# Local attention of a fused block: keys added in threes on VectorE, residual and bias as matrix products

**Profile.** How to read it: one execution, slowest core, us unless ns; L and a number is a source line. 1 busy time by engine, 2 the same in 40 slices (tenths; PEclk the granted TensorE clock), 3 DMA queues, 4 the chain that set the end, 5 groups by cost and what they waited for, 6 DMA issues and landing times.

```text
span 1561.6 us, 32222 instructions
## 1 busy us (share of the span) xinstructions
PE 1398.8 (90%) x10386; PEld 1268.1 (81%) x10386; DVE 1159.5 (74%) x2564; ACT 914.8 (59%) x2521; POOL 459.9 (29%) x614
## 2 busy tenths in 40 slices
PE   7898999987899999958607999999999999999997
PEld 4566666666798888847507999999999999999997
DVE  0487777896688788737546888888888888888875
ACT  2333333332466666635416777787787777777875
POOL 2256656674000000005770232222222212222222
PEclk9899999998899999979857999999999999999998
DMA  4302110100111111125556677776777776777773
GB/s 143 96 21 85 35 35 25 38 21 21 35 36 33 33 36 33 27 65 165 169 174 225 214 202 232 233 211 208 237 230 206 225 248 196 230 225 226 207 222 73
DMA packets 146598, 209.96 MB, mean 134 GB/s; under 512 B 24142, under 2 KB 115996, under 8 KB 146396
## 3 DMA queue, kind: packets, MB, share of 16 engines
q1 hardware_dynamic: 132012, 188.88, 37.0%
q0 software_dynamic: 14448, 19.35, 7.4%
HBM read 170.20 MB, written 37.98 MB: 133 GB/s over the span
## 4 chain that ended last, share of the span: by engine, by line
PE 72%; DVE 8%; DMA 4%; issue 4%; SPq 4%; POOL 4%; ACT 2%; POOLq 0%; DVEq 0%; ACTq 0%
PE bank L968 30%; PE bank L996 14%; PE bank L672 6%; PE bank L684 5%; PE bank L656 3%; POOL xs_d L1430 3%; SPq L521 2%; DMA a_d<-mem 2%; PE bank L694 2%; PE bank L778 2%; PE bank L798 1%; SPq L514 1%; PE bank L757 1%; PE bank L960 1%; PE bank L696 1%
## 5 line engine op out<-in xcount | busy, mean ns | idle before, releaser
L968 PE MATMUL bank<-xmh,w12h 128*128 128x256 f32 (+1 forms) x1344 | 379.1, 282 | 1.4 <-DVE xml L1880 1.4
L968 PE MATMUL bank<-xmh,w12l 128*128 128x256 f32 (+1 forms) x1344 | 379.4, 282 | 0.0
L968 PE MATMUL bank<-xml,w12h 128*128 128x256 f32 (+1 forms) x1344 | 379.3, 282 | 0.0
L968 PEld LDWEIGHTS bank<-xmh,w12h 128*128 128x128 f32 x1344 | 259.0, 193 | 1.8 <-DVE xml L1880 1.8
L968 PEld LDWEIGHTS bank<-xml,w12h 128*128 128x128 f32 x1344 | 258.9, 193 | 0.0
L968 PEld LDWEIGHTS bank<-xmh,w12l 128*128 128x128 f32 x1344 | 258.9, 193 | 0.0
L1455 POOL DMA_INDIRECT out_rows<-mem,idm x77 | 123.9, 1609 | 442.1 <-ACT mem L1310 389.7
L1277 ACT ACTIVATE mem<-bank,mem 128x256 f32<-128x256 f32 (+1 forms) x336 | 152.9, 455 | 159.5 <-issue 105.8
L1880 DVE TENSOR_TENSOR w12l<-w,w12h 128x512 fp32r<-128x512 f32 x336 | 218.1, 690 | 28.0 <-ACT w12h L1297 28.0
L1904 DVE SCALAR_TENSOR_TENSOR mem<-bank,mem 128x256 f32<-128x256 f32 (+1 forms) x336 | 154.1, 458 | 109.9 <-ACT mem L1277 109.9
L1297 ACT CAST w12h<-w 128x512 fp32r<-128x512 f32 x336 | 191.7, 623 | 34.0 <-DMA w<-in_w 34.0
(11 more groups left out here) (216 smaller groups left out, 2792.9 us busy)
## 6 DMA issues: line engine op xcount, KB each, us to landing
w<-in_w SPq DMA_DIRECT2D x84, 1024.0 KB, 6.9
w3s<-in_w SPq DMA_DIRECT2D x42, 1024.0 KB, 6.5
mem<-xs_d SPq DMA_DIRECT2D x35, 258.0 KB, 3.1
mem<-in_xp SPq DMA_DIRECT2D x19, 384.0 KB
mem<-in_b SPq DMA_DIRECT2D x42, 128.0 KB
us_d<-mem SPq DMA_DIRECT2D x35, 128.0 KB, 2.4
mem<-us_d SPq DMA_DIRECT2D x32, 140.0 KB
mem<-a_d SPq DMA_DIRECT2D x35, 128.0 KB, 2.9
```

What stands on the lines that cost most here:

```text
L968: last = pe.matmul(ps, w[c], x[c], start=(q == 0), stop=(q == len(parts) - 1))
```

**Timings so far.**

| | before |
|---|---|
| time, median of 3 (lowest to highest) | 1573.16 us (1572.38 to 1575.41) |
| profiled execution: time, span | 1563.43 us, 1561.6 us |
| busy PE, DVE, ACT, POOL over the span | 90%, 74%, 59%, 29% |
| first stage, 160 to 200 us: busy PE, DVE, ACT, POOL | 36.49, 29.70, 14.62, 24.57 us of 40 |
| the same, 320 to 360 us | 31.50, 37.22, 12.77, 24.73 us of 40 |

**Task.**

```python
h = tok(x)                         # patches @ W_lin + b, class token, positions: (64, 37, 256)
h = concat([h, txt], axis=1)       # (64, 69, 256)
h = h + attn(layernorm(h))         # local attention
h = h + ffn(layernorm(h))          # full attention, then a mixture of 8 experts, 2 of them per token
def attn(x):                       # windows of 4 positions, stride 2, 16 heads of 16
    xw = x[:, idx]; q, k, v = split(xw @ w_qkv)
    p = softmax(q k^T * 256**-0.5) # within the window
    o = (p v) @ w_out + b_out      # per window
    return zeros.at[:, idx].add(o) # a position lies in up to two windows
```

**Patch.** VectorE adds keys 3 to 5 to keys 0 to 2 after the weighted values, and `gather` adds three keys instead of six. `l_project` adds the residual, as a product of the identity with `h_sb`, and the bias, as two F32R products of a high and a low part; ScalarE copies the sum back to `h_sb`, and VectorE's `l_ready` only takes the statistics, one step later. Two tiles share a bank in the transposes, the gather and the projection, and are copied out by one instruction; embeddings from the ninth on use one bank. `turns` comes ahead of `gather` in a step. The padding rows are sent when the counts are there, and the second slot's `load_w12` comes after the first slot's `load_x` and `load_down`.

```diff
+def embed_bank(n):
+    return n % 2 if n < 8 else 0
...
+        bout_h, bout_l = (sb(f"bout_{n}", [1, D], F32R) for n in "hl")
+        cnt_r = sb("cnt_r", [1, 3, 128], F32R)
...
-            sp.wait_ge(d_exp, 1)
+            sp.wait_ge(d_pad, 1)
             for e in range(E):
...
+            sp.wait_ge(d_exp, 1)
             load_w12(0, 0)
-            load_w12(1, 1)
...
                 if isinstance(j, int) and j < 2:
+                    if j == 1:
+                        load_w12(j, s)
                     load_x(j, s, R)
                     load_down(j, s)
...
+            psX2, psV, psL = ([bank[n][:, q * D:(q + 1) * D] for q in range(2)] for n in (2, 3, 1))
...
-            def embed(n, j=0):
+            def embed(n):
                 s = n % 2
+                ps = psE[embed_bank(n)]
                 pe.wait_ge(a_xin[s], (n // 2 + 1) * 32)
-                need(pe, a_h0, n - 1)
-                if j >= 3:
-                    pe.wait_ge(l_h1, 2 * (j - 3) + s + 1)
+                need(pe, a_h0, n if n > 8 else n - 1)
...
+            def turns(*pair):
+                need(pe, a_xnT, pair[0])
+                for a in pair:
+                    pe.wait_ge(a_xn, a + 1)
+                    transposes(psX2[a % 2], xn[a % 2]).then_inc(a_tr, 1)
...
+            def gather(j):
                 pe.wait_ge(w_av, j + 1)
+                need(pe, l_oT, j)
+                for q in range(2):
+                    for c in range(KC):
+                        for k in range(KV6 // 2):
+                            last = pe.matmul(psV[q][:, c * 128:(c + 1) * 128], wval[:, q, k, c * 128:(c + 1) * 128],
+                                             ident[:], start=(k == 0), stop=(k == KV6 // 2 - 1))
                 last.then_inc(l_tr, 1)
...
+            def l_project(j):
+                need(pe, l_h1, 2 * j)
                 edge = 0 if j == 0 else 2 if j == WT - 1 else 1
+                for q in range(2):
+                    for n, row in enumerate((bout_h, bout_l)):
+                        pe.matmul(psL[q], cnt_r[:, edge, :], row[:], start=(n == 0), stop=False)
+                    pe.matmul(psL[q], ident[:], h_sb[:, 2 * j + q, :], start=False, stop=False)
+                    if q == 0:
+                        pe.wait_ge(l_oT, j + 1)
+                    for c in range(KC):
+                        last = pe.matmul(psL[q], oT[:, q, c * 128:(c + 1) * 128], wout_sb[:, c, :], start=False,
+                                         stop=(c == KC - 1))
+                last.then_inc(l_mm, 1)
...
+                new = [turn_of(i) for i in new_tiles(j, 4)]
+                if new:
+                    turns(*new)
+                if j >= 2:
+                    gather(j - 2)
+                for a in new:
+                    project(a)
                 if j + 7 < len(EMB):
+                    embed(j + 7)
+                if j >= 2:
+                    l_project(j - 2)
...
+            def a_turned(*pair):
+                act.wait_ge(a_tr, pair[-1] + 1)
+                need(act, a_mm, pair[0])
+                turned = bank[2][:, :].rearrange("p (s n) -> p s n", s=2)
+                half_ = slice(0, 2) if len(pair) == 2 else slice(pair[0] % 2, pair[0] % 2 + 1)
+                act.copy(xnT[:, half_, :], turned[:, half_, :]).then_inc(a_xnT, len(pair))
...
+            def l_turned(j):
+                act.wait_ge(l_tr, j + 1)
+                need(act, l_mm, j)
+                act.copy(oT[:].rearrange("p q n -> p (q n)"), bank[3][:, :]).then_inc(l_oT, 1)
+
+            def h1_out(j):
+                act.wait_ge(l_mm, j + 1)
+                act.copy(h_sb[:, 2 * j:2 * j + 2, :].rearrange("p q n -> p (q n)"), bank[1][:, :]).then_inc(l_h1, 2)
...
+            for j in range(WT + 4):                     # ScalarE
+                if new_tiles(j, 4):
+                    a_turned(*(turn_of(i) for i in new_tiles(j, 4)))
                 if 2 <= j < WT + 2:
+                    l_turned(j - 2)
...
+                for n, i in enumerate(new_tiles(j, 4)):
+                    if n == 1:
+                        w_exp_tile(j)
+                    qkv_out(turn_of(i))
...
+                if j >= 4:
+                    l_norms(j - 4)
...
+                if 2 <= j < WT + 2:
+                    h1_out(j - 2)
...
-            def l_add(i):                               # VectorE
-                dve.wait_ge(l_mm, i + 1)
-                v.tensor_tensor(h_sb[:, i, :], psE[i % 2], h_sb[:, i, :], ALU.add).then_inc(l_h1, 1)
-                dve.wait_ge(l_h1, i + 1)
+            def l_ready(i):
+                dve.wait_ge(l_h1, i // 2 * 2 + 2)
                 l_stats(i)
...
             def w_values(j):
+                cv.tile(j)
...
-                last.then_inc(w_av, 1)
+                cv(last)
+                v.tensor_tensor(wval[:, :, 0:3, :], wval[:, :, 0:3, :], wval[:, :, 3:6, :], ALU.add).then_inc(w_av, 1)
...
+            for j in range(WT + 3):
                 if j < WT:
                     w_scores(j)
                 for i in new_tiles(j, 6):
                     a_stats(turn_of(i))
...
+                if j >= 3:
+                    l_ready(2 * (j - 3))
+                    l_ready(2 * (j - 3) + 1)
                 if j < WT:
                     w_sums(j)
                 if 1 <= j <= WT:
                     w_values(j - 1)
...
             cd(v.tensor_copy(count[:], psG[1][:, 256:256 + E]))
+            v.tensor_tensor(spare_u[:], count[0:1, :], expc[0:1, 0:E], ALU.add).then_inc(d_pad, 1)
```

More of the change, by code:

```diff
@@ L264, in program @@
         s_setup = sem("s_setup")
+        s_bias = sem("s_bias")
         s_zero = sem("s_zero")
@@ L281, in program @@
         xn = [sb(f"xn{s}", [128, D]) for s in range(2)]
-        xnT = [sb(f"xnT{s}", [128, D]) for s in range(2)]
+        xnT = sb("xnT", [128, 2, D])
         kv = carve(ab, 128, SLOTS, 2 * D)
@@ L301, in program @@
         w6 = [sb(f"w6{s}", [128, 32, KV6]) for s in range(2)]
-        w_qk, w_sub, w_exp, w_av, w_edge = (sem(n) for n in ("w_qk", "w_sub", "w_exp", "w_av", "w_edge"))
+        w_qk, w_sub, w_exp, w_cv, w_av, w_edge = (sem(n) for n in ("w_qk", "w_sub", "w_exp", "w_cv", "w_av", "w_edge"))
         w_ch, w_rec, w_wt, w_cp = (sem(n) for n in ("w_ch", "w_rec", "w_wt", "w_cp"))
@@ L307, in program @@
         resc = [carve(region_b, 128, D) for s in range(2)]
-        oT = [carve(ab, 128, D) for s in range(2)]
+        oT = carve(ab, 128, 2, D)
         lst = [sb(f"lst{s}", [128, 6]) for s in range(2)]
@@ L399, in program @@
         spare_u = sb("spare_u", [1, E], U32)
-        d_exp, d_ch = sem("d_exp"), sem("d_ch")
+        d_exp, d_pad, d_ch = sem("d_exp"), sem("d_pad"), sem("d_ch")
         s_pad = sem("s_pad")
@@ L485, in _ @@
                     load_a(j + 8)
-                if j >= 3:
-                    store_l(j - 3)
+                if j >= 4:
+                    store_l(j - 4)
                 if j == 4:
@@ L498, in _ @@
                       .then_inc(s_zeroed, 16)
-            for j in range(WT - 3, WT):
+            for j in range(WT - 4, WT):
                 store_l(j)
@@ L647, in transposes @@
                 return last
-            def embed(n, j=0):
+            def embed(n):
                 s = n % 2
+                ps = psE[embed_bank(n)]
                 pe.wait_ge(a_xin[s], (n // 2 + 1) * 32)
-                need(pe, a_h0, n - 1)
-                if j >= 3:
-                    pe.wait_ge(l_h1, 2 * (j - 3) + s + 1)
+                need(pe, a_h0, n if n > 8 else n - 1)
                 for c in range(PC):
[L656 to L664, removed]
+                    pe.matmul(ps, xin[s][:, c, :], wl_sb[:, c, :], start=(c == 0), stop=False)
+                pe.matmul(ps, erow[s][:, 0:128], erow[s][:, 128:], start=False, stop=True).then_inc(a_emb, 1)
+            def turns(*pair):
[3 more added lines that the diff above has]
+                    transposes(psX2[a % 2], xn[a % 2]).then_inc(a_tr, 1)
             def project(a):
@@ L671, in project @@
                     for c in range(KC):
-                        last = pe.matmul(dst[:, 0:hi - lo], xnT[s][:, c * 128:(c + 1) * 128],
+                        last = pe.matmul(dst[:, 0:hi - lo], xnT[:, s, c * 128:(c + 1) * 128],
                                          wqkv_sb[:, c, lo:hi], start=(c == 0), stop=(c == KC - 1))
                 last.then_inc(a_mm, 1)
-            def gather(i):
-                j, q = i // 2, i % 2
+            def gather(j):
                 pe.wait_ge(w_av, j + 1)
[L680 to L685, removed]
-                last.then_inc(l_tr, 1)
@@ L688, in l_project @@
[L688 to L694, removed]
-                edge = 0 if j == 0 else 2 if j == WT - 1 else 1
-                pe.matmul(psE[q], cnt_sb[:, edge, :], bout_sb[:], start=False, stop=True).then_inc(l_mm, 1)
+                need(pe, l_oT, j)
@@ L700, in _ @@
             pe.wait_ge(s_qkvw, 16)
-            turn(0)
-            turn(1)
+            turns(0, 1)
             project(0)
```

(70 more changed lines are left out.)

**Effect.** New time over old: 0.974, so faster.

| | before | after |
|---|---|---|
| median (lowest to highest) | 1574.29 us (1572.38 to 1575.76) | 1533.44 us (1531.15 to 1534.99) |
| profiled execution: time, span | 1563.43 us, 1561.6 us | 1534.31 us, 1532.5 us |
| busy PE, DVE, ACT, POOL | 90%, 74%, 59%, 29% | 89%, 77%, 60%, 33% |

The ratio is 0.974, 95% interval 0.9722 to 0.9758. The medians differ by 41 us and the two profiles by 29 us: the times of the kernel before, over all its runs, fall in two groups, 1564 to 1566 us and 1571 to 1578 us, and the first profile is of the lower group (the last experiment shows where the groups differ).

What follows compares the result with a forecast made beforehand. The prediction took TensorE to bound the first stage before and VectorE after; 36 us from some eleven steps and 6 us at the stage's end summed to -42 us, giving 1532 us, between 1517 and 1549 us.

Steps and rivals of the forecast that it cites:

- the threes: First stage's steps: the gather halves, 2.8 us off TensorE, while VectorE takes on an add of about 1.75 us.
- the padding and the loads: Order of padding and weight loads before the experts: taken as worth 0 to 4 us, none counted.
- TensorE bounded the first stage: First stage before the change: a step of 19.9 us, nearly all of it TensorE's.
- What left TensorE's step beside the gather: First stage's steps: 0.9 us ahead of the projection and 0.8 us of copy waits go, 0.5 us comes back.
- VectorE as the new limit: First stage after: VectorE sets the step at 16.4 us with short waits, TensorE needing 15.9 us.
- The residual's move: First stage's steps: identity products add about 1.1 us on TensorE; VectorE drops two additions of 0.42 us.
- The end of the stage: First stage's last two gathers, 8.29 and 7.25 us, are halved, less 1.75 us for the add: 6 us saved.
- the prediction had 36: First stage's steps: some eleven save about 3.3 us each, 36 us; the last steps stay near 15.5 us.

Runs made afterwards that it cites:

- the last experiment: The kernel before, unchanged, run once more for a profile of its upper group of times: 1575.88 us.

**Why the prediction was right in its time, and wrong in its main term.**

The main cause of the 41 us is time that TensorE spent waiting for copies in each step of the first stage, and that the sharing of banks and the order of the products took away; it is not the adding of keys in threes, to which the prediction gave most. With the threes and the residual's product both left out, and the rest of the change kept, the kernel took 1531.45 us, against 1533.44 with all of it and 1575.86 for the kernel before measured beside it. Its step is 16.97 us, with TensorE busy 119.48 of 120 us; it had been 19.92 us. Of the 2.95 us between them some 1.9 are waits, 0.5 a shorter gather and projection, and 0.6 the bias, whose F32R products are cheaper (0.67 us for two tiles instead of 1.24). Beside the steps, the padding and the loads give 6.5 of the 41 us, and some 12 are the kernel before's slower executions, below. The gap between gather and projection in the kernel before, two copies by ScalarE with the transposes between them:

```profile
208.97 0.38 ACT mem L1082
...
209.49 0.42 PE bank L646 x2
...
209.94 0.38 ACT xnT L1056
...
210.36 5.43 PE bank L672 x16
```

- **That TensorE bounded the first stage** was right: 36.49 of 40 us busy, and the whole chain of a step its own.
- **What left TensorE's step beside the gather** was undersized: the prediction took 1.2 us off (0.9 and 0.8 of waits, 0.5 back for the identity products less the bias), and with all of the change but the threes the step measured 17.83 us, 2.1 less. The pieces, from the chains of the kernel before and of that kernel: 0.88 us ahead of the product by `w_out`, where it waited for the copy of an embedding out of the same bank; 1.41 us from gather to projection, of which 0.44 is left; 0.48 us in the gather (5.57 to 5.36) and the projection (5.43 to 5.16), for which the prediction had no term; and, the other way, 0.2 us for bias, residual and `w_out` together (3.41 to 3.65), where it had 0.5. Only the order was put back by itself: with the gather ahead of the transposes again the step grew by 0.98 us, 0.71 of it gap and 0.27 in the projection, and the kernel by 11.3 us, from 1537.58 to 1548.86. The others are read from the chains, and why the gather is 0.2 us shorter isn't shown.
- **The threes** were to take 2.8 us off TensorE's step, and did; but VectorE's add of 1.76 us made VectorE the limit at 16.87 us, so that they gave 1.0 us a step, and the whole change is only 4 us below the change without them (1533.44 and 1537.58). Put on the kernel before by themselves they gave nothing that can be told (1568.14 and 1571.94): the granted clock fell to 0.83, and the halved gather took 5.12 us at the lower level.
- **VectorE as the new limit** was right, at 16.4 us in the prediction and 16.87 measured. About as much as the missing half microsecond, 0.26 us in each of two, is in the weighted products: 1754 ns for 128x1536 before and 2013 after.
- **The residual's move** from VectorE to TensorE and ScalarE gained nothing without the threes: it costs TensorE 0.86 us a step, and with it undone too the kernel was 6 us quicker than the change without the threes alone (1531.45 and 1537.58). Whether it pays beside the threes, where VectorE is the limit, wasn't tried.
- **The end of the stage** was to save 6 us, two gathers halved less one add, and saved none: the two last gathers fell from 15.5 only to 10.0 us, two adds took 3.5 us, and from the last gather's end to the last store 11.4 us go by instead of 8.0, with the projection of both last tiles (3.9 us) behind the gather, where one tile's 1.5 us stood.
- **The start** loses some 7 us, for which the prediction had no term: the first weighted product comes at 86.2 us instead of 78.8 (79.9 and 80.4 in two more profiles with the old stage, 86.3 to 86.7 in three more with the new). VectorE's first statistics already come 3.1 us later (38.1 and 35.1 us) and its first scores 4.3 us (59.0 and 54.7): TensorE waits 0.7 us for the common copy of two tiles ahead of each of the first projections, where it had not waited, and the first of them took 8.09 us instead of 6.43. Another 2.4 us come between the second scores and the first weighted product, where VectorE waits 2.25 us for the exponential, which ScalarE now makes behind a copy of the projection.
- **The padding and the loads** were counted as nothing and give 6.5 us: 1539.92 us with the old order of them put back, 1533.44 with the new.

So that the sum, 42 us, met the measured 41 is luck: its terms were off in both directions, and it was worked out from the profile of an execution of 1563.43 us but taken from a median of 1573. Between the two profiles fifteen steps gave 31.7 us (280.05 to 248.36) where the prediction had 36 (at 3.3 us a step, though its own 19.9 and 16.4 us differ by 3.5); the start took 7.4 back and the end 1.8, which leaves the 22.5 at the last store; the loads add 6.5. That is the 29 us between the profiles. The other 12, up to the medians' difference, are that the kernel before mostly ran slower than in its profile: in one of 1575.88 us its first stage ended 8.9 us later, with a granted clock of 0.79 from 120 to 160 us. The whole change, and the changes without the threes, without the threes and the residual, and without the loads' part, each ran within some 4 us in four runs. That the shorter waits are why is not shown: without the threes the clock stayed at 1.00 from 120 to 320 us, but in the whole change it fell to 0.93 and 0.90 from 240 to 320 us, where TensorE waits for VectorE. The Trainium skill (TensorE: Matmul & The Clock Gate, section HAM oscillation) says that idle gaps between a kernel's products send the clock back; here a wait of 2.41 us was followed by the lower level in one execution, and one of 2.40 us at the same place in another was not.

**What to carry to other kernels.**

Where the chain is one engine's from end to end, add up its idle time in a step before its work: a bank shared by two jobs and copies waited for between two products cost 1.9 us of 19.9 here, as much as two thirds of what halving the gather takes off, and taking them away loads no other engine. Moving work to the next busiest engine gains only up to that engine's own step, and here it gained nothing that could be told while the waits were still there. A prediction that meets the time may still have its terms wrong; leave out the term that carries it and run that.

**What the runs showed of the hardware.**

Halving a product can cost what it saves: with the threes alone TensorE did less in a step, its granted clock fell from 1.00 to 0.83 from 160 to 200 us, and the step stayed at 20.4 us, though its idle gaps in a step were those of the kernel before (0.88, 0.55 and 0.24 us). And VectorE and GpSimd held each other up where both read arrays at the same time. From 160 to 280 us after, then before (xcount | busy us, mean ns):

```profile
L1563 DVE TENSOR_TENSOR mem<-mem,w 128x1536 f32<-128x1536 f32 x10 | 19.7, 2013 | 1.1 <-DVE erec L1553 1.1
...
L1410 POOL TENSOR_TENSOR ew<-ew,smax 128x256 f32<-128x256 f32 x7 | 12.7, 1807 | 0.6
```

```profile
L1389 POOL TENSOR_TENSOR ew<-ew,smax 128x256 f32<-128x256 f32 x5 | 3.2, 638 | 0.4
```

GpSimd's product of 128x256 took 638 ns before, where it ran while VectorE waited for TensorE, and 1807 ns after, beside VectorE's weighted products, which grew from 1754 to 2013 ns. Where the two met in the kernel before, at 359 us, they took as long there: 2.03 us, and 3.96 us for two weighted products. The Trainium skill (SBUF — State Buffer, section Who interferes with whom) says that a VectorE instruction with two inputs in SBUF contends with a GpSimd instruction that reads there; the trace agrees, in that both became longer.
